# Turned reciprocals by matmul, key padding on GpSimd, a ring of four expert tiles, tables loaded ahead of loops

**Profiler page.** One profiled execution on the slowest core, in us unless ns is written; L12 is line 12 of the kernel. 1 busy time (PEld: TensorE's weight loads), 2 busy tenths in 40 slices (PEclk: granted clock), 3 DMA queues, 4 the chain that ended last, 5 costly groups with the idle time before them and its releaser, 6 DMA issues. The chain is left out here.

```text
span 2367.8 us, 44826 instructions
## 1 busy us (share of the span) xinstructions
PE 2018.2 (85%) x12912; PEld 1193.4 (50%) x12913; DVE 1549.2 (65%) x3503; ACT 1323.1 (56%) x3127; POOL 548.7 (23%) x587
## 2 busy tenths in 40 slices
PE   4499989998999997999634898999899999998795
PEld 3266666766767675666432333343343334333573
DVE  4578777777878773333363987877777787880343
ACT  1165555655655664555411376777677677776342
POOL 0153433433434431222205003000300120000132
PEclk6699999999999998999856699999999999999798
DMA  9210000000000001111120000000000000000213
GB/s 260 64 31 19 17 18 17 29 21 18 17 17 28 21 6 57 39 37 38 53 75 9 0 1 10 1 1 2 10 1 2 1 10 1 1 1 1 97 39 93
DMA packets 67722, 69.03 MB, mean 29 GB/s; under 512 B 8703, under 2 KB 58760, under 8 KB 66882
## 3 DMA queue, kind: packets, MB, share of 16 engines
q1 hardware_dynamic: 60546, 53.70, 8.3%
q0 software_dynamic: 6976, 12.84, 1.6%
HBM read 41.50 MB, written 26.44 MB: 29 GB/s over the span
## 5 line engine op out<-in xcount | busy, mean ns | idle before, releaser
L1262 DVE TENSOR_REDUCE a_halfmax<-ps 128x2 f32<-128x1024 f32 x512 | 601.7, 1221 | 132.2 <-PE ps L1149 130.4
L1372 ACT ACTIVATE a_probT<-ps 128x512 f32<-128x512 f32 x1024 | 544.6, 601 | 248.1 <-PE ps L1202 247.1
L1202 PE MATMUL ps<-a_qm,a_padded 64*128 64x512 f32 x1024 | 362.8, 445 | 28.4 <-ACT a_padded L1325 18.0
L537 ACT ACTIVATE a_prob<-a_masked,a_negmax 128x256 f32<-128x256 f32 (+1 forms) x512 | 249.2, 488 | 210.6 <-DVE a_negmax L468 209.2
L1202 PEld LDWEIGHTS ps<-a_qm,a_padded 64*128 64x128 f32 x1024 | 160.4, 186 | 328.3 <-ACT a_probT L1372 276.7
L1149 PE MATMUL ps<-a_padded,a_qs 64*128 64x512 f32 x1024 | 284.6, 475 | 43.6 <-DVE a_halfmax L1262 24.4
L358 PE MATMUL ps<-a_xnb,a_w_qk 128*128 128x512 f32 x512 | 255.0, 623 | 36.6 <-DMA a_w_qk<-in_qkv 19.0
L1212 PE MATMUL ps<-a_probT,a_vaug 128*32 128x512 f32 x2048 | 275.0, 609 | 0.7 <-ACT a_probT L1372 0.7
L317 POOL TENSOR_TENSOR a_qk<-a_rope 128x512 f32<-128x512 f32 x128 | 163.3, 1288 | 332.0 <-DVE a_rope L451 330.4
L809 POOL DMA_INDIRECT rows_out<-e_y,e_tag x120 | 117.2, 977 | 306.5 <-DMA rows_out<-e_y,e_tag 161.7
L468 DVE CUSTOM_DVE_ANT_0 a_masked<-ps,mask 128x256 f32<-128x256 f32 (+1 forms) x512 | 177.2, 399 | 9.7 <-PE ps L381 9.6
(11 more groups left out here) (188 smaller groups left out, 3231.4 us busy)
## 6 DMA issues: line engine op xcount, KB each, us to landing
a_w_qk<-in_qkv SPq DMA_DIRECT2D x16, 512.0 KB, 3.5
e_xt<-rows_in SPq DMA_DIRECT2D x120, 65.0 KB, 1.8
rows_in<-n_zeros SPq DMA_DIRECT2D x1, 4940.0 KB, 40.4
up<-in_up SPq DMA_DIRECT2D x2, 2048.0 KB, 14.2
down<-in_down SPq DMA_DIRECT2D x2, 2048.0 KB, 7.8
n_got<-rows_out SPq DMA_DIRECT2D x16, 256.0 KB, 5.2
rows_in<-n_zeros SPq DMA_DIRECT2D x1, 2860.0 KB, 53.1
x<-in_x SPq DMA_DIRECT2D x8, 256.0 KB, 5.6
```

What stands on the lines that cost most here:

```text
L537: nc.scalar.activation(prob[:, m % 2, h, keys(m)], masked[:, m % 2, h, keys(m)], ACT.Exp, bias=negmax[:, m % 2, h:h + 1], scale=-1.0, accu ...
L1202: nc.tensor.matmul(line_bank(n), padded[rows, k % G, HEADS[i] % 2, kt * P:(kt + 1) * P], qm[rows, k % 2, qc * CH:(qc + 1) * CH], start=Tru ...
L1262: nc.vector.tensor_reduce(halfmax[:, k % 2, t, pair::2, c], banks, AX.X, ALU.max, negate=True).then_inc(dve_free, 1)
L1372: nc.scalar.activation(probT[:, u % NPB, :], line_bank(n), ACT.Exp, scale=HD1 ** -0.5).then_inc(line_free, 1)
```

**Old kernel.**

| what | value |
|---|---|
| median of three runs | 2368.81 us |
| the profiled execution, its own time | 2369.6 us |
| its span | 2367.8 us |
| TensorE busy | 2018.2 us (85%) |
| VectorE busy | 1549.2 us (65%) |
| ScalarE busy | 1323.1 us (56%) |
| GpSimd busy | 548.7 us (23%) |
| granted TensorE clock, mean of the span | 0.931 |

**Task.**

```python
B, S, D = 4, 1024, 128
x  = hidden                                   # (4, 1024, 128)
xn = layernorm(x)
x  = x + attn0(xn) + moe0(xn)                 # 16 heads of 64, rope; queries of a block of 128 see
                                              # the keys of their own and the block before (band)
                                              # moe0: 8 experts, top 2, silu(x@Wg)*(x@Wu) @ Wd, F=512
xn = layernorm(x)
x  = x + attn1(xn) + moe1(xn)                 # 16 heads of 8, rope, full attention over 1024 keys
                                              # moe1: 8 experts, top 1 with capacity, relu(x@w1+b1)@w2+b2
```

**Modification.** In the banded attention the reciprocals are no longer widened by VectorE and transposed; TensorE multiplies a broadcast column of them, 64 wide, by the identity, one matmul for each head. In the full attention ScalarE keeps the key strips once, in a new tile "ks", and GpSimd writes the two padded copies from it; the strips are made at steps 7 to 10 of a phase instead of 9 to 12. The experts' input tiles go round in a ring of four with a semaphore each, instead of two. ScalarE's table is loaded by an instruction of its own ahead of each part that needs one. The norm's small loads are issued before the gathered rows.

```diff
@@ layer_norm @@
+            for dst, src in first:
+                sp.dma_start(dst, src).then_inc(first_loaded, 16)
             for i in range(NC if plan else 0):
                 for k in range(top):
                     sp.dma_start(got[:, k, tiles(i), :], rows[k, :, tiles(i), :]).then_inc(x_ready[i], 16)
-            for dst, src in first:
-                sp.dma_start(dst, src).then_inc(first_loaded, 16)
...
+            nc.scalar.preload_act_table(ACT.Sqrt)
@@ banded_attention @@
-                    pe.wait_ge(wide_ready, ONE + b * NB + m + 1)
-
+                    pe.wait_ge(recip_done, ONE + b * NB + m + 1)
                     for pair in range(2):
-                        nc.tensor.transpose(ps[:, 6, 256 + pair * W:256 + (pair + 1) * W], wide[:, m % 2, pair * P:(pair + 1) * P], ident[:])
+                        for odd in range(2):
+                            nc.tensor.matmul(ps[odd * HD:(odd + 1) * HD, 6, 256 + pair * W:256 + (pair + 1) * W],
+                                             rinv[:, m % 2, 2 * pair + odd:2 * pair + odd + 1].to_broadcast([P, HD]), ident[:],
+                                             start=True, stop=True)
...
                     dve.wait_ge(prob_ready, ONE + (b * NB + m + 1) * GH)
-                    nc.vector.reciprocal(rinv[:], rowsum[:, m % 4, :]).then_inc(recip_done, 1)
-                    dve.wait_ge(recip_done, ONE + b * NB + m + 1)
                     dve.wait_ge(ctx_summed, ONE + b * NB + max(m - 1, 0))
-                    nc.vector.tensor_copy(wide[:, m % 2, :].rearrange("p (h d) -> p h d", d=HD),
-                                          rinv[:, :, None].to_broadcast([P, GH, HD])).then_inc(wide_ready, 1)
+                    nc.vector.reciprocal(rinv[:, m % 2, :], rowsum[:, m % 4, :]).then_inc(recip_done, 1)
@@ route @@
+            nc.scalar.preload_act_table(ACT.Exp)
@@ experts @@
-    xt, xT = sb(name + "xt", [P, 2, RW]), sb(name + "xT", [P, 2, P])
+    xt, xT = sb(name + "xt", [P, UNROLL, RW]), sb(name + "xT", [P, 2, P])
...
-                    sp.dma_start(xt[:, j, :], rows_in[bass.ds(s, 1), :, :].rearrange("a p d -> p (a d)")).then_inc(x_loaded[j], 16)
+                    sp.dma_start(xt[:, at, :], rows_in[bass.ds(s, 1), :, :].rearrange("a p d -> p (a d)")).then_inc(x_loaded[at], 16)
...
-                    pe.wait_ge(x_loaded[j], ONE + (i * (UNROLL // 2) + at // 2 + 1) * 16)
+                    pe.wait_ge(x_loaded[at], ONE + (i + 1) * 16)
...
+            nc.scalar.preload_act_table(ACT.Silu if swiglu else ACT.Relu)
...
-            dve.sem_inc(tagged, 2)
+            dve.sem_inc(tagged, UNROLL)
@@ full_attention @@
-    SPREAD_AT = 9
+    SPREAD_AT = 7
...
+            def pad(line, b, k):
+
+                for c in range(NQC):
+                    line.wait_done(pool, ("spread", k, 1, c))
+                    alone(pool)
+                    for odd in range(2):
+                        ins = nc.gpsimd.tensor_scalar(padded[:, k % G, odd, c * CH:(c + 1) * CH],
+                                                      ks[:, k % 2, c * CH:(c + 1) * CH].bitcast(F32), strip[:, 2 + odd:3 + odd], None,
+                                                      ALU.mult)
+                    ins.then_inc(padded_ready, 1)
...
+                pad(line, 0, 0)
+                pad(line, 0, 1)
                 scatter.step(pool, 0)
...
+                if not (last and k + 2 >= G):
+                    pad(line, b, k + 2)
                 if k == G:
                     scatter.step(pool, b + 1)
...
                 if n == 0:
-                    line.wait_done(pe, ("spread", k, 1, NQC - 1))
+                    pe.wait_ge(padded_ready, ONE + (b * G + k + 1) * NQC)
...
-                if kind:
-                    for odd in range(2):
-                        ins = nc.scalar.activation(padded[:, k % G, odd, at], bank, ACT.Identity, bias=strip[:, 1 + odd:2 + odd],
-                                                   scale=strip[:, 3 + odd:4 + odd])
-                else:
-                    ins = nc.scalar.activation(qs[:, k % 2, at], bank, ACT.Identity, bias=strip[:, 0:1])
-                return ins
+                return nc.scalar.activation((ks if kind else qs)[:, k % 2, at], bank, ACT.Identity, bias=strip[:, kind:kind + 1])
...
+                    if unit[0] == "spread" and unit[1] >= 2 and unit[2:] == (1, 0):
+                        act.wait_ge(padded_ready, ONE + (b * G + unit[1] - 1) * NQC)
```

More of the change, by code:

```diff
@@ L231, in banded_attention @@
     masked = sb("a0_masked", [P, 2, GH, 2 * W])
-    negmax, rowsum, rinv = sb("a0_negmax", [P, 2, GH]), sb("a0_rowsum", [P, 4, GH]), sb("a0_rinv", [P, GH])
+    negmax, rowsum, rinv = sb("a0_negmax", [P, 2, GH]), sb("a0_rowsum", [P, 4, GH]), sb("a0_rinv", [P, 2, GH])
     prob, probT = sb("a0_prob", [P, 2, GH, 2 * W]), sb("a0_probT", [P, 2, 2 * GH, W])
-    wide, scale, ctxT = sb("a0_wide", [P, 2, GH * HD]), sb("a0_scale", [P, 2, 2, W]), sb("a0_ctxT", [P, 2, 2, W])
+    scale, ctxT = sb("a0_scale", [P, 2, 2, W]), sb("a0_ctxT", [P, 2, 2, W])
     qk_loaded, v_loaded, xnb_ready = sem("a0_qk_loaded"), sem("a0_v_loaded"), sem("a0_xnb_ready")
@@ L241, in banded_attention @@
     prob_turned, probT_act, probT_dve = sem("a0_prob_turned"), sem("a0_probT_act"), sem("a0_probT_dve")
-    wide_ready, ctx_summed, scale_ready, ctxT_ready = sem("a0_wide_ready"), sem("a0_ctx_summed"), sem("a0_scale_ready"), sem("a0_ctxT_ready")
+    ctx_summed, scale_ready, ctxT_ready = sem("a0_ctx_summed"), sem("a0_scale_ready"), sem("a0_ctxT_ready")
     out_ready, out_added, recip_done = sem("a0_out_ready"), sem("a0_out_added"), sem("a0_recip_done")
@@ L773, in experts @@
     y = sb(name + "y", [P, 2, D])
-    x_loaded, y_stored = [sem(name + f"x_loaded{j}") for j in range(2)], [zero_sem(name + f"y_stored{j}") for j in range(2)]
+    x_loaded, y_stored = [sem(name + f"x_loaded{at}") for at in range(UNROLL)], [zero_sem(name + f"y_stored{j}") for j in range(2)]
     tagged, tag_ready = sem(name + "tagged"), sem(name + "tag_ready")
@@ L824, in _ @@
                     down_of = pe.value_load(expert[0:1, bass.ds(s, 1)], min_val=0, max_val=E - 1)
-                    pe.wait_ge(x_loaded[j], ONE + (i * (UNROLL // 2) + at // 2 + 1) * 16)
+                    pe.wait_ge(x_loaded[at], ONE + (i + 1) * 16)
                     pe.wait_ge(xT_ready, ONE + s)
-                    nc.tensor.transpose(ps[:, 0, 0:P], xt[:, j, 0:D], ident[:]).then_inc(x_turned, 1)
+                    nc.tensor.transpose(ps[:, 0, 0:P], xt[:, at, 0:D], ident[:]).then_inc(x_turned, 1)
                     pe.wait_ge(h_ready, ONE + s)
@@ L896, in _ @@
                     dve.wait_ge(x_turned, ONE + s + 3)
-                    nc.vector.tensor_copy(tags[:, at, :], xt[:, j, D:D + 2].bitcast(U32)).then_inc(tagged, 1)
+                    nc.vector.tensor_copy(tags[:, at, :], xt[:, at, D:D + 2].bitcast(U32)).then_inc(tagged, 1)
                     dve.wait_ge(y_ready, ONE + s + 1)
@@ L919, in full_attention @@
     qs, qm = (sb("a1_" + n, [P, 2, S], F32R) for n in ("qs", "qm"))
-    padded = sb("a1_padded", [P, G, 2, S], F32R)
+    ks, padded = sb("a1_ks", [P, 2, S], F32R), sb("a1_padded", [P, G, 2, S], F32R)
     vaug = sb("a1_vaug", [P, TB, NH, SH])
@@ L932, in full_attention @@
     v_zeroed, spread_ready = sem("a1_v_zeroed"), sem("a1_spread_ready")
-    max_joined = sem("a1_max_joined")
+    max_joined, padded_ready = sem("a1_max_joined"), sem("a1_padded_ready")
     weighted, summed_kept, recip_ready = sem("a1_weighted"), sem("a1_summed_kept"), sem("a1_recip_ready")
@@ L1388 @@
     "router1": (D, E), "bo1": (P, D), "qkv1": (P, 5, D), "wo1": (P, D), "bias1": (P, 5),
-    "cos1": (P, S), "sin1": (P, S), "spread": (P, 2, G, P), "strip": (P, 5),
+    "cos1": (P, S), "sin1": (P, S), "spread": (P, 2, G, P), "strip": (P, 4),
     "up1": (P, E, F), "bup1": (P, E * FB), "down1": (P, E * FB, D), "bdown1": (1, E, D),
@@ L1544, in lay_out @@
     odd = [(np.arange(P) // rows % 2 == i).astype(f) for i in range(2)]
-    d["strip"] = np.stack([np.zeros(P, f), one * odd[0], one * odd[1], odd[0], odd[1]], 1)
+    d["strip"] = np.stack([np.zeros(P, f), one, odd[0], odd[1]], 1)
     d["up1"] = c(a["L1_ffn_w1"].transpose(1, 0, 2))
```

**Forecast.** TensorE was taken to bound the kernel nearly everywhere. Terms 8 - 18 + 2 - 13 - 1 - 9 = -31 us, about -34 with VectorE's relief in the first attention, gave 2335 us, between 2318 and 2353.

**Outcome.** The kernel now needs 1.5% less time.

| kernel | median us | ratio to before (95% interval) |
|---|---|---|
| before | 2368.62 | 1 |
| after | 2335.96 (2332.42 to 2339.0) | 0.9854 (0.9842 to 0.9866) |

The account below looks back on a forecast made before the run.

Parts of the forecast that it names:

- either the preload or the ring ends this wait, so it counts once, -13: First expert stage: TensorE's 0.70 us wait for the next tile, once in each of 19 rounds, ends by either part: -13 us.
- -18 for the shorter hold, +2 for the start: Second attention: key banks come free 0.86 us sooner, 0.65 taken for each of 28 strips, -18 us; padding at the start, +2.
- GpSimd's padding has most of a phase to spare: Second attention: GpSimd's padding was claimed to have ample time except at the start, where it costs +2 us.
- -17 for the ended wait, +25 for the matmuls, about 3 of relief: First attention: widening copy's 18.5 us wait nearly all goes, -17; matmuls +0.2 us per block, +25; some VectorE relief, total -31 to about -34.
- The way to a slower kernel: First attention: 64-row matmuls not overlapping in pairs, 0.86 us instead of 0.31, +70 us, with late padding; chance of slower 0.04.
- the late padding: Second attention: GpSimd's padding coming late besides, part of the slower case of about 2395 us; no size of its own given.
- the 2395 us: Whole kernel: forecast time if the 64-row matmuls did not overlap in pairs and GpSimd's padding came late.
- -9: Second norm: VectorE's 10.33 us wait for the small loads ends, less about 1.3 for delayed first tiles: -9 us.
- The 1.3 us taken off for a later first tile: Second norm: small loads issued first were claimed to delay the first tiles by about 1.3 us.

**Why the prediction was right in sum and wrong in three of its steps.**

The prediction, 2335 us, met the measured 2335.96 us. The kernel got faster for three reasons, each shown by a kernel that had it alone: table loads taken out of the experts' loop (19.0 us by the runs, 14.9 in the profile's stage), key strips that ScalarE writes once instead of twice, so that it holds a PSUM bank half as long (15.9 us, with GpSimd's padding and the earlier strips together), and small loads issued first (10.1 us). The matmuls in place of the transposes took about 5 us of that back (5.7 by the ratio to the change without them, 6.6 by stage, 1.1 when they were the only change, with an interval up to 4). That the sum is so close is in part luck: two of the wrong steps below were made up for by things that the prediction did not weigh.

- **First experts: "either the preload or the ring ends this wait, so it counts once, -13".** The size was near (-12.8 us by stage), the step was wrong. With the tables preloaded and nothing else the kernel took 2351.97 us, 19.0 less; with the ring of four alone 2368.25 us, 2.7 less, an interval that includes no change; with two tiles in place of the ring the whole change keeps its time (ratio 0.985 against 0.9854). The trace gave TensorE's idle time to the load of the tile because that came last. The same table load also delayed ScalarE's activation and so VectorE's products, which TensorE turns before the next tile, and that held the next step nearly as long: with four buffers the step was still 3.68 us instead of 3.16. Only the common cause was worth anything. The Trainium skill, "ScalarE: Activation LUTs", "What ACT_TABLE_LOAD costs", gives 1283 ns for the instruction, and by that figure the trace agrees (1283 ns, 38 times). The drain of about 1380 ns that the section adds shows nowhere here: with the ring alone, a load from 1100.49 us on ends at 1101.77, and the next function starts at 1101.79.
- **Full attention: "-18 for the shorter hold, +2 for the start".** The sum was right: -15.0 us by stage, -15.9 by the kernel with this part alone. "GpSimd's padding has most of a phase to spare" was wrong. With the strips left at steps 9 to 12 the padding made the kernel 8.7 us slower: it was needed at step 14 and came 1.4 us late in each of 14 phases, 19.7 us in all, which ate the 18.0 us of the ended wait, and in the profile of that kernel TensorE's clock was at half in 13 stretches of the loop besides, 11 of them just after such a wait, against two in all before. The move to steps 7 to 10, which the prediction did not weigh, was slower by 4.2 us alone and yet is what turns the loss into the gain: together they give 15.9 us. That it was part of the change is why the sum held. The start of the stage did grow by 1.4 us.
- **Banded attention: "-17 for the ended wait, +25 for the matmuls, about 3 of relief".** The sum, +5, stands beside +6.6 us by stage, but not by the path that was forecast. The matmuls were sized well: 0.49 us for 0.31, so 0.18 x 128 = 23 us. The wait was mis-sized: it fell from 18.5 to 10.9 us only. What remains is the time until VectorE gets to the reciprocal itself, which in its order stands behind the scaling of the block before. But TensorE's wait for ScalarE's copy of the values ended too (11.4 us), and away from the batch starts the stage did not get slower: all its blocks but five take 1.2 us less in all. The loss is at the three starts of a batch, 13.0 us: TensorE's wait there for GpSimd's copy of the activations grew from 5.6 to 11.1 us, and the work after it ran at half clock (the first four instructions of the projections took 3.78 us instead of 1.98). Two blocks with a long wait for issue gave 5.2 us back. The three kernels with the matmuls all show this, and none of the eight without them has the longer wait. The last of GpSimd's scatters ahead of its copy lands 4.1 us after its issue instead of 2.3; why it does is not shown.
- **The way to a slower kernel** was that the half-width matmuls would not overlap in pairs (0.86 us); they do: eight instructions in 0.49 us, 61 ns each. Its second half, the late padding, for which the 2395 us leave some 15 us without a working, was real, and is what the kernel with the padding alone shows.
- **Second norm: "-9".** -10.2 us by stage, 10.1 us with the order of the loads alone. The 1.3 us taken off for a later first tile were too much: it came 0.7 us later with the new order alone, and 0.1 in the whole change (VectorE's wait 15.07 and 14.54 us, before 14.41).

**What to carry to other kernels.**

A wait names only what came last. Before pricing its removal, look at what else the same late event held up: with a second late thing 0.1 us behind, a deeper buffer gives next to nothing and the common cause gives all. When work goes to a slower engine, count the steps from where it becomes ready to where it is first needed in the program's order, prefetches included; moving the producer two steps was a loss alone and the whole of the gain in company. When a longer path on TensorE replaces a copy on another engine, do not read its price from the mean of a stage: line up the blocks of the two traces. Here the ordinary blocks together cost nothing, and the loss sat at three places where TensorE waited longer and then ran at half clock.

**What the runs showed of the hardware.**

GpSimd's multiplication of 128x512 fp32 by a column took 1563 ns (median of 64), longer than its addition of two such tiles, 1277 ns, and than its plain cast of the same size, 610 ns. The Trainium skill, "GPSIMD Engine Reference", "Engine selection", has GpSimd's two-input operations about twice as slow as VectorE's and one-input ones roughly at line rate. For two inputs the traces agree: VectorE's addition of two such tiles took 691 ns. For one input the cast is fast, and the multiplication is not. Where the padding is given to GpSimd, 1.56 us an instruction is the figure that decides whether it comes in time.

TensorE's clock, of its two levels 1.2 and 2.4 GHz, was at the lower from 279.6 to 286.2 us in the kernel after, around an idle time of 3.93 us; in the kernel before, with 1.88 us idle at the same place, it stayed at the higher one. The three kernels with the matmuls all have the lower clock at the three starts of a batch. Of the eight without them, with about 1.9 us idle there, three have it for 3.4 us at the first start and two at the third, so the shorter idle time did not always leave the clock alone. So a wait of a few microseconds on TensorE can come with a further loss in the work behind it.
